# Next batch's x and h in memory of their own, z by token halves, h tiles 4 to 7 converted inside the first row-product steps

## The chip, the cores and the metric

The kernel runs on one core of a Trainium2 chip. The metric is the device time of one execution in microseconds (us), the median over runs. In this text PE is the matrix engine, DVE the vector engine, ACT the scalar engine, POOL the GpSimd engine, and SP the queue from which nearly all DMAs are issued.

## The reference

For each of 8 batches x[b] (1024 tokens by 512) goes through one graph layer:

```
h   = relu(layernorm(x))
z_l, z_g, v = h @ W_lang.T, h @ W_grav.T, h @ W_V.T
A_l = max(cosine similarity of the rows of z_l, 0), zero diagonal
A_g = exp(-|z_g[i] - z_g[j]|^2 / 2 sigma^2),        zero diagonal
K_l = A_l * adj / row sum;   K_g = A_g * adj / row sum
out = x + ((w K_l + (1 - w) K_g) @ v) @ W_O.T
```

W_O is folded into W_V at the start. adj is 1024 by 1024. The products are made in float16 pairs: every operand is split into a high and a low half, and each product is three passes (high high, high low, low high).

## The kernel before

Tokens come in T = 8 tiles of 128. A batch goes through four stages on PE.

1. `diag`: four pieces, the 16 diagonal 128x128 blocks of z z^T (language L and gravity G).
2. `v`: eight pieces, one for each token tile, 12 matmuls of 128x512 each. The product reads the tile of hT (h transposed).
3. `off`: 20 pieces, the upper triangle of both z z^T, kept in `tri`. The lower triangle is had by POOL copying columns of `tri` into `plane` (`split_planes`, L567), a DMA transpose to `planeT` (`transpose_planes`, L476) and ACT writing that into the rows (`merge_planes`, L720).
4. Row products: in steps s = 0 to 8. In step s PE makes the next batch's z pieces 2s and 2s+1 (`z_next`; z is made for batch b+1 while batch b's rows are multiplied), and then row s-1 of K times v (`aggregate`, L1149). For the row products DVE masks row s+2 (`mask`, L855 and L866, ending in the row weight wr, L875), mixes both kinds of weights (`combine`, L880) after ACT has scaled the language part (`scale_language`, L725), and row s+1 is split into high (ACT, `high_row`, L711) and low (DVE, `low_row`, L885). SP then transposes both halves by DMA into KT (`transposes`, L459).

In DVE's program a step of stage 4 is: low z(2s), mask L of row s+2, low z(2s+1), low_row(s+1), mask G of row s+2, combine(s+2), then the output of row s-1 (L984). In ACT's program it is: high z(2s), high z(2s+1), high_row(s+1), scale_language(s+2), merge_planes(s+3) for L and for G. The last batch has another order and is not touched by the change.

The next batch's h is made during stages 2 and 3: SP loads x tiles into `xl` (four slots, which are the memory of two of the three KT buffers, so the loads wait for this batch's first diagonal piece), DVE takes statistics (L771), POOL makes the layer norm's factors, ACT normalises (`make_h`, L601) and writes the high half (`high_h`, L610), DVE the low half (`low_h`, L763) into `hn` (the memory of kn), and SP transposes the tile into hT by DMA (`transpose_h`, L387). The table `order` puts h tile k behind v piece k+2, and tiles 6 and 7 behind off pieces 0 and 1. All eight must have landed before the first z piece of the next batch and before kn is written (`high_row`, step 0).

Pieces of diag, v, off and z use a ring of four PSUM banks, and a piece waits until the piece four before it has been read by DVE. z piece k is, by `z_tile`, kind k // 8, output part k % 4 and token half k // 4 % 2: first both token halves of L, then both of G.

Ahead of the first batch a head does the weights (pieces wo, vo, w0, w1), the first h, the first z, and three small pieces mx that spread a maximum over the partitions. The list `head` sets the order on all engines and the bank of each piece.

## Time and profile before

| | |
|---|---|
| median of 3 runs | 1259.3 us (1257.1 to 1260.07) |
| profiled execution | 1256.9 us, span 1255.0 us |
| PE busy | 1240.1 us (99%) |
| DVE busy | 824.3 us (66%) |
| ACT busy | 528.2 us (42%) |
| POOL busy | 276.4 us (22%) |
| chain that ended last | PE 88%, DVE 5%, DMA 2%, ACT 2%, issue 2% |
| granted TensorE clock | full in all slices |

PE works through nearly the whole span; what it does not work is less than 15 us. A change of the order on other engines can only take from that remainder, or add to it. Busy shares over the span hide the stages: within stage 4 DVE is busy for about eight tenths of the time or more in the first steps. A row of the timeline gives the start from the span's beginning, the duration, the engine, the line, what is written and read, and in square brackets the idle time of the engine before it with what ended it.

### The profile page before, as it was taken

The page shows a single profiled execution, that of the slowest core. Times are in us where ns is not written, and L with a number is a line of the kernel's source. Part 1 is how long each engine was busy: PE and PEld are TensorE (multiplying, and loading weights), DVE is VectorE, ACT ScalarE, POOL GpSimd, SP SyncE. Part 2 cuts the span into 40 slices and gives each one's busy share as a digit, 9 for nine tenths or more (in the row PEclk, how much of TensorE's full clock was granted, in tenths as well). Part 3 has the DMA queues.
Part 4 walks back from the last instruction along what each step waited for, and adds up shares of the span by engine and source line. Part 5 has one row for each costly group of instructions (what it writes and reads, how often), then busy time and mean ns, then how long its engine had stood idle before and what let it go on. Part 6 is the DMA issues. An engine that isn't in the chain of part 4 may idle for free.

```text
span 1255.0 us, 19606 instructions
## 1 busy us (share of the span) xinstructions
PE 1240.1 (99%) x7475; PEld 656.1 (52%) x7475; DVE 824.3 (66%) x2009; ACT 528.2 (42%) x769; POOL 276.4 (22%) x585
## 2 busy tenths in 40 slices
PE   7999999999999999999999999999999999999998
PEld 4465544655446554555446454465544655446653
DVE  5456776477754777457864678647876377763785
ACT  4334445244534345343462534524355244531331
POOL 3013231132402223032230313113222132400000
PEclk9999999999999999999999999999999999999999
DMA  6016478364874559653695637845478364971157
GB/s 252 1 34 139 89 182 184 108 151 97 196 177 119 121 111 206 153 145 76 139 205 164 120 82 164 192 133 139 89 171 198 99 144 101 201 180 61 51 114 189
DMA packets 337022, 171.76 MB, mean 137 GB/s; under 512 B 300960, under 2 KB 301088, under 8 KB 335904
## 3 DMA queue, kind: packets, MB, share of 16 engines
q1 hardware_dynamic: 336928, 170.51, 57.8%
q8 instruction: 59, 0.97, 0.3%
q14 instruction: 35, 0.29, 0.1%
HBM read 79.69 MB, written 16.84 MB: 77 GB/s over the span
## 4 chain that ended last, share of the span: by engine, by line
PE 88%; DVE 5%; issue 2%; DMA 2%; ACT 2%; SPq 0%; POOLq 0%; POOL 0%; ACTq 0%; DVEq 0%
PE bank L1011 66%; PE bank L1149 21%; DMA tri<-in_L_gnn_W_lang_dram 1%; DMA planeT<-plane 1%; ACT mask_g L720 1%; DVE mask_g L866 1%; ACT mask_l L720 0%; ACT mask_l L725 0%; PE bank L998 0%; DVE zT L757 0%; DVE mask_l L866 0%; DVE mask_g L855 0%; DMA adjm<-in_adj_dram 0%; DVE mask_l L855 0%; DVE xr L984 0%
## 5 line engine op out<-in xcount | busy, mean ns | idle before, releaser
L1011 PE MATMUL bank<-zT 128*128 128x128 f16 (+3 forms) x3456 | 380.2, 272 | 0.0
L1011 PE MATMUL bank<-hT,W 128*128 128x512 f16 x1536 | 341.6, 379 | 0.0
L1011 PEld LDWEIGHTS bank<-zT 128*128 128x128 f16 x3456 | 258.8, 98 | 123.6 <-DVE tri L916 0.3
L1149 PE MATMUL bank<-v,KT 128*128 128x512 f16 x1152 | 256.2, 379 | 0.3 <-DMA KT<-rows 0.3
L1011 PEld LDWEIGHTS bank<-hT,W 128*128 128x128 f16 x1536 | 150.1, 98 | 178.8 <-issue 0.6
L567 POOL COPY plane<-tri 128x256 uint16<-128x256 uint16 (+3 forms) x182 | 143.3, 823 | 258.6 <-DMA planeT<-plane 216.0
L1149 PEld LDWEIGHTS bank<-v,KT 128*128 128x128 f16 x1152 | 112.6, 98 | 135.8 <-issue 1.1
L725 ACT ACTIVATE mask_l<-mask_l,wr 128x1024 f32<-128x1024 f32 x64 | 73.4, 1147 | 231.3 <-DVE wr L875 231.3
L1011 PE MATMUL bank<-W,hT 128*128 128x512 f16 x768 | 168.4, 379 | 0.0
L757 DVE TENSOR_TENSOR zT<-bank,zT 128x512 f16<-128x512 f32 x128 | 87.3, 686 | 95.1 <-ACT zT L596 95.1
L880 DVE SCALAR_TENSOR_TENSOR mask_l<-mask_g,wr,mask_l 128x1024 f32<-128x1024 f32 x64 | 86.8, 1357 | 52.1 <-ACT mask_l L725 51.4
L1011 PEld LDWEIGHTS bank<-W,hT 128*128 128x128 f16 x768 | 74.8, 98 | 87.3
L916 DVE SCALAR_TENSOR_TENSOR tri<-bank,col,rows 128x512 f32<-128x512 f32 (+3 forms) x160 | 91.7, 586 | 40.1 <-PE bank L1011 39.6
L596 ACT ACTIVATE zT<-bank 128x512 f16<-128x512 f32 x128 | 70.1, 580 | 86.9 <-PE bank L1011 86.9
L552 POOL TENSOR_SCALAR_AFFINE_SELECT adjm<-adjm 128x128 f32<-128x128 f32 x64 | 27.5, 431 | 346.1 <-DMA adjm<-in_adj_dram 346.1
L734 ACT ACTIVATE tri<-tri,beta 128x1024 f32<-128x1024 f32 (+3 forms) x64 | 49.5, 774 | 115.9 <-DVE tri L916 115.8
L1149 PE MATMUL bank<-v,rows 128*128 128x512 f16 x384 | 85.5, 379 | 1.1 <-DVE xr L984 1.1
L984 DVE SCALAR_TENSOR_TENSOR xr<-bank,vun,xr 128x512 f32<-128x512 f32 x64 | 47.7, 745 | 56.4 <-PE bank L1149 43.6
L720 ACT ACTIVATE mask_l<-planeT 128x256 uint16<-128x256 uint16 (+6 forms) x49 | 65.9, 1346 | 26.2 <-DMA planeT<-plane 26.2
L757 DVE TENSOR_TENSOR v<-bank,v 128x512 f16<-128x512 f32 x64 | 43.9, 686 | 47.3 <-ACT v L596 47.3
L601 ACT ACTIVATE KT<-KT,ln 128x512 f32<-128x512 f32 x56 | 45.4, 812 | 63.3 <-POOL ln L539 62.6
L656 ACT ACTIVATE tri<-bank 128x128 f32<-128x128 f32 x128 | 25.1, 283 | 96.5 <-PE bank L1011 96.5
(96 smaller groups left out, 999.6 us busy)
## 6 DMA issues: line engine op xcount, KB each, us to landing
adjm<-in_adj_dram SPq DMA_DIRECT2D x64, 512.0 KB, 3.8
xr<-in_x_dram SPq DMA_DIRECT2D x64, 256.0 KB, 3.0
out_dram<-xr SPq DMA_DIRECT2D x64, 256.0 KB, 2.3
KT<-in_x_dram SPq DMA_DIRECT2D x56, 256.0 KB, 4.1
rows<-row_dram SPq DMA_DIRECT2D x8, 1024.0 KB, 5.5
v<-in_x_dram SPq DMA_DIRECT2D x4, 512.0 KB, 9.5
tri<-in_L_gnn_W_O_dram SPq DMA_DIRECT2D x4, 256.0 KB, 3.4
tri<-in_L_gnn_W_V_dram SPq DMA_DIRECT2D x4, 256.0 KB, 4.9
```

Of the source, the lines that this page charges most:

```text
L567: ins = nc.gpsimd.tensor_copy(planes_of(plane, m, i)[:, :, j:j + n, :], words)
L596: nc.scalar.activation(split_target(kind, k, HI), split_source(kind, where), ACT.Copy).then_inc(hi_ready[kind], 1)
L601: nc.scalar.activation(t, t, ACT.Relu, bias=ln[:, i, 3:4], scale=ln[:, i, 1:2]).then_inc(h_ready, 1)
L720: nc.scalar.activation(halves(masked(m, i)[:, 0:i * P].bitcast(U16).rearrange("p (j f) -> p j f", j=i)), planes_of(planeT, m, i), ACT.Copy ...
L725: nc.scalar.activation(masked(L, i), masked(L, i), ACT.Copy, scale=wr[:, i % 2, L:L + 1]).then_inc(lscaled, 1)
L734: nc.scalar.activation(t, t, ACT.Exp, scale=beta[:, 0:1]).then_inc(exp_ready, 1)
L757: nc.vector.tensor_tensor(split_target(kind, k, LO), split_source(kind, where), split_target(kind, k, HI), ALU.subtract).then_inc(lo_ready ...
L880: nc.vector.scalar_tensor_tensor(masked(L, i), masked(G, i), wr[:, i % 2, G:G + 1], masked(L, i), ALU.mult, ALU.add).then_inc(k_ready, 1)
L916: return nc.vector.scalar_tensor_tensor(tri_at(m, i, j, n), src, col[:, m, i:i + 1], rows[:, m, j * P:(j + n) * P], op, op)
L984: nc.vector.scalar_tensor_tensor(xr[:, i % 2, :], product_bank(i, last)[:, :], vun[:, 0:1], xr[:, i % 2, :], ALU.mult, ALU.add).then_inc(o ...
L1011: last = nc.tensor.matmul(dst, lhs(pl), rhs(pr), start=at == 0, stop=at == n - 1)
L1149: last = nc.tensor.matmul(product_bank(i, last_batch)[:, :], KT_of[i % KN][:, pl, j, :], v[:, pr, j, :], start=at == 0, stop=at == T * len ...
```

## The change

`xl` and `hn` get memory of their own. The loads of x no longer wait for the diagonal piece, and step 0's `high_row` no longer waits for the h transposes. z piece k becomes kind k // 4 % 2, part k % 4, token half k // 8: pieces 0 to 7 need only h tiles 0 to 3. In stages 2 and 3 only h tiles 0 to 3 are made (tile k behind v piece k+3); tiles 4 to 7 are converted and transposed in the row-product steps 0, 1 and 2 (one, one and two tiles). The statistics of tiles 6 and 7 move to off pieces 1 and 2. PE's z piece 8 waits for all eight tiles. SP writes the row of norms ahead of h tile 0's transpose. The head is written anew in the same sense.

```diff
-    H_BEHIND = 2
+    H_BEHIND = 3
+    H_LATE = {0: (4,), 1: (5,), 2: (6, 7)}
+    STATS_AT = {1: 6, 2: 7}
...
-    ROW_WRITE = 1
+    ROW_WRITE = 0
...
-        hn = kn[:, :, :].rearrange("p a n -> p (a n)").rearrange("p (i f) -> p i f", i=2)
-        xl = KT[:, :, :, :, :].rearrange("p a q j n -> p (a q j n)").bitcast(F32).rearrange("p (t d) -> p t d", t=XL)
+        hn = sb("hn", [P, 2, 2 * D], F16)
+        xl = sb("xl", [P, XL, D])
...
-        head = pieces("wo", range(KC), (4, 5, 6, 7)) + pieces("vo", (0, 1), (4, 5)) + pieces("mx", (0,), (6,)) + \
+        head = pieces("wo", range(KC), (4, 5, 6, 7)) + pieces("vo", (0, 1), (4, 5)) + pieces("mx", (0,), (7,)) + \
...
-            return k // (KC * HALF), k % KC, k // KC % HALF
+            return k // KC % 2, k % KC, k // (2 * KC)
...
-                    sp.wait_ge(full["diag"], nth(DG, b, 0))
                     for i in range(XL):
                         load_xl(b + 1, i)
-                    for i in range(T):
+                    for i in range(T // 2):
...
                     if not last and s + 3 < T:
                         transpose_planes(s + 3)
+                    if not last:
+                        for i in H_LATE.get(s, ()):
+                            transpose_h(b, i)
...
+            def convert_h(b, i):
+
+                high_h(b, i)
+                if i + 1 < T:
+                    make_h(b + 1, i + 1, xl[:, (i + 1) % XL, :])
...
                     if s + 1 < T and not last:
                         high_row(b, last, s + 1)
+                    if not last:
+                        for i in H_LATE.get(s, ()):
+                            convert_h(b, i)
                     if s + ahead < T:
                         scale_language(b, s + ahead)
...
-                if i == 0 and not last:
-
-                    for k in range(2):
-                        act.wait_ge(hT_landed[k], landed(b, T - 1))
...
                     if s + 1 < T and not last:
                         low_row(b, s + 1)
+                    if not last:
+                        for i in H_LATE.get(s, ()):
+                            low_h(b, i)
                     if s + ahead < T and not last:
                         mask(b, s + ahead, G, last)
                         combine(b, s + ahead)
...
-                        if k == 0:
+                        if k in (0, 2 * KC):
                             for j in range(2):
-                                pe.wait_ge(hT_landed[j], landed(b, T - 1))
+                                pe.wait_ge(hT_landed[j], landed(b, T // 2 - 1 if k == 0 else T - 1))
```

How the change moves instructions, at three places. First PE in the head. `bank<-ident,v` are transposes of h tiles (4 each), `bank<-mask_l,tri` the vo pieces (4 fp32 products each), `bank<-ident,wide` the mx pieces, `bank<-ident,tri` transposes of weights (w0 and w1), and `bank<-hT,W` z pieces of 12. Before, from the first mx piece:

```order
L998 MATMUL bank<-ident,wide 128x128
L998 MATMUL bank<-ident,v 128x128 x8
L1060 MATMUL bank<-mask_l,tri 128x512 x4
L998 MATMUL bank<-ident,v 128x128 x8
L1060 MATMUL bank<-mask_l,tri 128x512 x4
L1011 MATMUL bank<-hT,W 128x512 x12
L998 MATMUL bank<-ident,v 128x128 x4
L1011 MATMUL bank<-hT,W 128x512 x12
```

After:

```order
L1007 MATMUL bank<-ident,wide 128x128
L1007 MATMUL bank<-ident,v 128x128 x8
L1069 MATMUL bank<-mask_l,tri 128x512 x8
L1007 MATMUL bank<-ident,v 128x128 x8
L1020 MATMUL bank<-hT,W 128x512 x24
L1007 MATMUL bank<-ident,wide 128x128
L1007 MATMUL bank<-ident,tri 128x128 x8
L1020 MATMUL bank<-hT,W 128x512 x12
L1007 MATMUL bank<-ident,tri 128x128 x8
L1020 MATMUL bank<-hT,W 128x512 x12
L1007 MATMUL bank<-ident,v 128x128 x8
```

Both vo pieces now stand together ahead of h tiles 2 and 3, z pieces 0 and 1 follow each other, and h tiles 4 to 7 stand later, between later z pieces.

Second, DVE in row-product step 0 of a batch. The rows with `mask_l` as output are mask L, those with `mask_g` mask G, `zT` are low z, `rows<-mask_l,rows` is low_row(1), and the rows with `deg` belong to the row weight. Before:

```order
L757 TENSOR_TENSOR zT<-bank,zT 128x512
L855 SCALAR_TENSOR_TENSOR mask_l,part<-mask_l,adjm 128x256
L866 SCALAR_TENSOR_TENSOR mask_l,part<-tri,adjm 128x768
L757 TENSOR_TENSOR zT<-bank,zT 128x512
L885 TENSOR_TENSOR rows<-mask_l,rows 128x1024
L855 SCALAR_TENSOR_TENSOR mask_g,part<-mask_g,adjm 128x256
L866 SCALAR_TENSOR_TENSOR mask_g,part<-tri,adjm 128x768
L872 TENSOR_REDUCE deg<-part 128x2
```

After, where `hn<-xl,hn` is low_h of tile 4:

```order
L762 TENSOR_TENSOR zT<-bank,zT 128x512
L860 SCALAR_TENSOR_TENSOR mask_l,part<-mask_l,adjm 128x256
L871 SCALAR_TENSOR_TENSOR mask_l,part<-tri,adjm 128x768
L762 TENSOR_TENSOR zT<-bank,zT 128x512
L890 TENSOR_TENSOR rows<-mask_l,rows 128x1024
L768 TENSOR_TENSOR hn<-xl,hn 128x512
L860 SCALAR_TENSOR_TENSOR mask_g,part<-mask_g,adjm 128x256
L871 SCALAR_TENSOR_TENSOR mask_g,part<-tri,adjm 128x768
L877 TENSOR_REDUCE deg<-part 128x2
```

One row is new, between low_row(1) and mask G of row 2. In the same place of step 1 stands one such row, and in step 2 two of them.

Third, SP in steps 0 and 1. `planeT` is `transpose_planes`, `KT<-rows` the high and the low half of row 1, `adjm` the load of an adjacency row, `rows<-kn` row 2. Before:

```order
L476 DMA_TRANSPOSE planeT<-plane 128x12x128 [waits merged1,planes_ready]
L459 DMA_TRANSPOSE KT<-rows 128x8x128 [waits k_hi]
L459 DMA_TRANSPOSE KT<-rows 128x8x128 [waits k_split]
L417 DMA adjm<-in_adj_dram 128x1024 [waits wr_ready]
L476 DMA_TRANSPOSE planeT<-plane 128x16x128 [waits merged1,planes_ready]
L459 DMA_TRANSPOSE rows<-kn 128x8x128 [waits k_hi]
```

After:

```order
L475 DMA_TRANSPOSE planeT<-plane 128x12x128 [waits merged1,planes_ready]
L387 DMA_TRANSPOSE hT<-hn 128x8x128 [waits h_lo]
L458 DMA_TRANSPOSE KT<-rows 128x8x128 [waits k_hi]
L458 DMA_TRANSPOSE KT<-rows 128x8x128 [waits k_split]
L417 DMA adjm<-in_adj_dram 128x1024 [waits wr_ready]
L475 DMA_TRANSPOSE planeT<-plane 128x16x128 [waits merged1,planes_ready]
L387 DMA_TRANSPOSE hT<-hn 128x8x128 [waits h_lo]
L458 DMA_TRANSPOSE rows<-kn 128x8x128 [waits k_hi]
```

The transpose of h tile 4, which waits for its low half, now stands ahead of row 1's transposes in the one queue, tile 5's ahead of row 2's, and tiles 6 and 7 ahead of row 3's.

## Rows read from the trace of the kernel before

**Rows 1.** Page, part 1: busy time and share of each engine.

```profile
PE 1240.1 (99%) x7475; PEld 656.1 (52%) x7475; DVE 824.3 (66%) x2009; ACT 528.2 (42%) x769; POOL 276.4 (22%) x585
```

**Rows 2.** Waits of PE: engine, line, for what; total us, times, longest.

```profile
PE bank L998 <- DVE hT L757: 1.9, 2, 1.2
PE bank L998 <- DVE wall L801: 1.5, 1, 1.5
```

**Rows 3.** Timeline, PE, head: start, duration, what, idle before.

```profile
16.64 1.04 PE L998 MATMUL bank<-ident,v 128*128 128x128 f32 x8
18.07 3.70 PE L1060 MATMUL bank<-mask_l,tri 128*128 128x512 f32 x8 [0.39 <-DVE wall L801]
22.95 0.66 PE L998 MATMUL bank<-ident,v 128*128 128x128 f32 x4 [1.19 <-DVE hT L757]
...
24.84 3.60 PE L1060 MATMUL bank<-mask_l,tri 128*128 128x512 f32 x8
28.28 2.75 PE L1011 MATMUL bank<-hT,W 128*128 128x512 f16 x12
...
44.29 20.88 PE L1011 MATMUL bank<-hT,W 128*128 128x512 f16 x96
```

**Rows 4.** Timeline, DVE and ACT, head.

```profile
26.65 0.69 DVE L757 TENSOR_TENSOR hT<-bank,hT 128x512 f16<-128x512 f32 x1
...
28.48 0.60 ACT L624 ACTIVATE mask_g<-bank 128x512 f32<-128x512 f32 x1 [0.90 <-PE bank L1060]
```

**Rows 5.** Timeline, PE, row products of batch 1.

```profile
310.52 5.34 PE L1011 MATMUL bank<-hT,W 128*128 128x512 f16 x24
...
331.24 5.34 PE L1011 MATMUL bank<-hT,W 128*128 128x512 f16 x24
```

**Rows 6.** Timeline, DVE, steps 1 and 2 of batch 1.

```profile
310.82 0.69 DVE L757 TENSOR_TENSOR zT<-bank,zT 128x512 f16<-128x512 f32 x1 [1.02 <-ACT zT L596]
...
316.83 0.16 DVE L875 TENSOR_TENSOR wr<-deg,wk 128x2 f32<-128x2 f32 x1
318.21 1.28 DVE L880 SCALAR_TENSOR_TENSOR mask_l<-mask_g,wr,mask_l 128x1024 f32<-128x1024 f32 x1 [1.22 <-ACT mask_l L725]
...
323.51 1.21 DVE L885 TENSOR_TENSOR rows<-mask_l,rows 128x1024 f16<-128x1024 f32 x1
```

**Rows 7.** Timeline, ACT, same stretch.

```profile
317.03 1.15 ACT L725 ACTIVATE mask_l<-mask_l,wr 128x1024 f32<-128x1024 f32 x1 [4.81 <-DVE wr L875]
...
320.49 1.05 ACT L596 ACTIVATE zT<-bank 128x512 f16<-128x512 f32 x2
```

**Rows 8.** Groups by line and form: low_h; busy, mean ns, idle before.

```profile
L763 DVE TENSOR_TENSOR kn<-KT,kn 128x512 f16<-128x512 f32 x56 | 38.3, 685 | 15.3 <-ACT kn L610 15.2
```

**Rows 9.** Timeline, POOL and DVE, step 0 of batch 1.

```profile
300.92 0.95 DVE L866 SCALAR_TENSOR_TENSOR mask_l<-tri,adjm 128x768 f32<-128x768 f32 x1
302.47 3.23 POOL L567 COPY plane<-tri 128x1024 uint16<-128x1024 uint16 x2 [13.05 <-DMA planeT<-plane]
304.73 1.78 DVE L866 SCALAR_TENSOR_TENSOR mask_g<-tri,adjm 128x768 f32<-128x768 f32 x1
```

**Rows 10.** Timeline, SP, one row's two KT transposes, batch 1.

```profile
324.65 2.61 SPq L459 DMA_TRANSPOSE KT<-rows  x2
```

**Rows 11.** Batch 0, row 7: low KT transpose issued, its landing, PE.

```profile
218.58 1.27 SPq L459 DMA_TRANSPOSE KT<-rows  x1
...
DMA to landing us min/median/max: 3.1/3.1/3.1
...
221.81 5.34 PE L1149 MATMUL bank<-v,KT 128*128 128x512 f16 x24 [0.28 <-DMA KT<-rows]
```

**Rows 12.** The same of batch 6, the last of the seven.

```profile
1121.64 1.27 SPq L459 DMA_TRANSPOSE KT<-rows  x1
...
DMA to landing us min/median/max: 3.0/3.0/3.0
...
1127.02 3.19 PE L1149 MATMUL bank<-v,KT 128*128 128x512 f16 x14
```

More of the change, by code:

```diff
@@ L104, in order @@
                 seq.append(("v", k))
-                if k >= H_BEHIND:
+                if 0 <= k - H_BEHIND < T // 2:
                     seq.append(("h", k - H_BEHIND))
@@ L108, in order @@
             seq.append(("off", k))
-            if not last and k < H_BEHIND:
-                seq.append(("h", T - H_BEHIND + k))
         return seq + [("v", k) for k in range(early, T)]
@@ L139, in gnn_kernel @@
     assert HALF == 2 and ZT == 2 * T and T % HB == 0 and RAW1_AT < OFF
-    assert (len(order(False)) - T + ZT) % PM == 0 and (KC, T) == (4, 8)
+    assert (len(order(False)) - T // 2 + ZT) % PM == 0 and (KC, T) == (4, 8)
     with ExitStack() as ctx:
@@ L308, in pieces @@
             return [((kind, k), n) for k, n in zip(ks, banks)]
-        head = pieces("wo", range(KC), (4, 5, 6, 7)) + pieces("vo", (0, 1), (4, 5)) + pieces("mx", (0,), (6,)) + \
-            pieces("w0", range(KC), (0, 1, 2, 3)) + pieces("h", (0, 1), (4, 5)) + pieces("vo", (2,), (6,)) + \
-            pieces("h", (2, 3), (4, 5)) + pieces("vo", (3,), (7,)) + \
-            [piece for k in range(KC - 1) for piece in pieces("z", (k,), (k,)) + pieces("h", (4 + k,), (4 + k,))] + \
-            pieces("z", (KC - 1,), (KC - 1,)) + pieces("mx", (1,), (7,)) + pieces("h", (T - 1,), (7,)) + pieces("w1", range(KC), (4, 5, 6, 7)) + \
-            pieces("z", range(KC, 3 * KC), (0, 1, 2, 3) * 2) + pieces("mx", (2,), (4,)) + pieces("z", range(3 * KC, ZT), (0, 1, 2, 3))
+        head = pieces("wo", range(KC), (4, 5, 6, 7)) + pieces("vo", (0, 1), (4, 5)) + pieces("mx", (0,), (7,)) + \
+            pieces("w0", range(KC), (0, 1, 2, 3)) + pieces("h", (0, 1), (4, 5)) + pieces("vo", (2, 3), (6, 7)) + pieces("h", (2, 3), (4, 5)) + \
+            pieces("z", (0, 1), (0, 1)) + pieces("mx", (1,), (6,)) + pieces("w1", (0, 1), (7, 4)) + pieces("z", (2,), (2,)) + \
+            pieces("w1", (2, 3), (5, 6)) + pieces("z", (3,), (3,)) + pieces("h", (4, 5), (7, 4)) + pieces("z", (4,), (0,)) + \
+            pieces("h", (6,), (5,)) + pieces("z", (5,), (1,)) + pieces("h", (7,), (6,)) + pieces("z", range(6, 3 * KC), (2, 3, 0, 1, 2, 3)) + \
+            pieces("mx", (2,), (4,)) + pieces("z", range(3 * KC, ZT), (0, 1, 2, 3))
         first = [piece for piece, n in head]
@@ L671, in batch @@
                     if kind == "h":
-                        high_h(b, k)
-                        if k + 1 < T:
-                            make_h(b + 1, k + 1, xl[:, (k + 1) % XL, :])
+                        convert_h(b, k)
                     if kind == "off" and ends_row(k):
@@ L943, in batch @@
                         ins.then_inc(off_done, 1)
+                        if k in STATS_AT and not last:
+                            statistics(STATS_AT[k], b)
                         if k in MASK_AT:
@@ L951, in batch @@
                         low_h(b, k)
[L952 to L953 removed]
+                        statistics(k + 2, b)
                 if not last:
```

11 lines of the change are left out of this document (4 added, 7 removed).

## The prediction

> **What bounds the kernel now.** I read the page first. PE is busy for 1240.1 of 1255.0 us [rows 1], so at most about 15 us can be won, and only where PE stands idle. The waits of PE say where. The head waits for DVE twice for an h tile (1.9 us together) and once for the maximum of a weight (1.5 us) [rows 2]; the rest is the first weight load, which the change leaves, and the last batch, which it leaves as well. In the seven batches before the last PE hardly waits at all.
>
> So the next question is not what is won but what is near to being late. The timeline of PE and SP gives the answer for row 7 of a batch, the last row product. In batch 0 the low half of KT is issued at 218.58, lands 3.1 us later at 221.7, and PE starts at 221.81 after 0.28 us of idleness [rows 11]. In batch 6 the issue is at 1121.64, the landing 3.0 us later at 1124.7, and PE starts at 1127.02 by itself [rows 12]. These are the first and the last of seven; read likewise, landing comes ahead of PE's start by 0.14, 1.60, 0.27, 0.48, 0.68, 1.73 and 2.33 us. The 0.14 of batch 0 is what passes between a landing and a start that waits for it, so the real slack is 0.14 less in each: 0, 1.46, 0.13, 0.34, 0.54, 1.59, 2.19.
>
> What makes KT late there? DVE and ACT run a loop by themselves in the row products. In step 1 of batch 1 DVE ends the row weight at 316.99 [rows 6]; ACT starts its scaling at 317.03 after 4.81 us of waiting for it [rows 7]; its merges follow, and its high z at 320.49 with no idle time ahead [rows 7], though these z pieces were done on PE at 310.52 + 5.34 = 315.86 [rows 5]. DVE waits for that high z (in the step before, 1.02 us), and for the scaled row (1.22 us) [rows 6], and then goes through its step to the next row weight. No link of it waits for PE, so what is put on DVE between low z and the row weight is added to every later row of the batch.
>
> **Part by part: the head.** mx 0 gets the bank of vo 3, not of vo 2, so vo 2 starts at once behind h tile 1, at about 17.5 (16.64 plus eight transposes of 0.11), not at 18.07. Each vo takes 3.44 (24.84 to 28.28) [rows 3]. With vo 3 right behind, h tiles 2 and 3 are transposed at about 24.4 to 25.3; their banks are free by then. What is late next is the conversion of these two tiles. Before, the low half of tile 3 starts at 26.65 and ends at 27.34 on DVE [rows 4]. Now the copy of vo 3 (0.60, a little under 0.5 in the sequence) stands ahead of it on ACT [rows 4], so it ends at about 27.8, and z 0 starts there, not at 28.28: 0.4 us won. Behind it, from z 0 to z 4 before is 44.29 - 28.28 = 16.0 us [rows 3]. The work in it is four z pieces of 12 x 0.216 = 2.59 (0.216 from 20.88 for 96 [rows 3]), four h tiles of 0.44, mx of 0.11 and 16 weight transposes of 0.11, 14.0 together. In the new order every bank is free when PE comes: the weights' low halves are needed for z 4 only after z 3 and two h tiles, and the chain of the maximum lies beside z 2. So 2.0 us go. Head: 2.4 us won. From both sides: not under 0.4 (if the wait for the maximum only moves), not over 4.9 (all waits of [rows 2] with the 0.39 [rows 3] and the slow restarts behind them).
>
> **Stages 1 to 3.** Four conversions of 0.685 [rows 8] leave DVE, and the loads come earlier. PE waits for DVE there only once in the program, for 0.2 us in batch 0. Worth 0.2, at least 0. The new queue order on SP (row of norms first) waits for v piece 3; nothing urgent is behind it. The cover is PE's ring of four banks, some 7 us of pieces.
>
> **Steps 0 to 2.** ACT gets high_h and make_h, 0.62 and 0.81, between high_row and its scaling, where it waits for 4.81 us in step 1 [rows 7]: nothing, also with two tiles in step 2 (2.1 us). DVE gets low_h, 0.685 long [rows 8], 0.6 from start to start as its ops overlap (310.82 to the next at 311.43), between low_row and mask G: 0.6 in step 0, 0.6 in step 1, 1.2 in step 2. By the loop above that is 2.4 us for the rows from 4 on. Nothing takes it back, since z waits for ACT and not for PE. Behind the row weight are queued the scaling, the merges and high z on ACT, then SP's plane transposes, all moved alike.
>
> Row 7 then lands 2.4 later, and PE waits for 2.4 less the slack: 2.40, 0.94, 2.27, 2.06, 1.86, 0.81, 0.21, together 10.6 us.
>
> The second new wait is z 8's, for h tile 7. In batch 1 low_row(3) ends at 323.51 + 1.21 = 324.72 [rows 6]; 1.2 of delay from steps 0 and 1 and 0.6 for tile 6's low half make 326.5; two transposes take 2.61 to issue [rows 10] and the last lands 1.85 later (3.1 less 1.27 [rows 11]): 331.0. PE comes to z 8 at 331.24 [rows 5]. By the same rule the seven batches are late by 1.05, -0.2, -0.1, 1.1, 1.1, 1.1 and -0.2. A wait of PE at z 8 is not added to that at row 7, because PE is then later there too; the larger of both counts. That changes only batch 5 (1.06 for 0.81). Sum: 10.8 us lost. SP's row transposes behind the h transposes move by 3 to 5 us in rows 1 to 3, where KT landed 9.0, 8.4 and over 5.2 us early: enough, but by little for row 3.
>
> From both sides: not under 0, if DVE has the time after all; and above, 3.6 more. The price for above comes from the port between DVE and POOL. Mask G of row 2 takes 1.78 where POOL copies at the same time, and the same size without a copy takes 0.95 [rows 9]. Batches 1, 2 and 6 now escape such a meeting in step 1, the other four do not and run 1.2 us later from there on. A shift of 0.6 may put these three into it too: 3 x 1.2 = 3.6. I take little of it.
>
> The Trainium skill (SBUF — State Buffer, Who interferes with whom) says that a DVE instruction with two SBUF inputs and a GpSimd instruction that reads SBUF exclude each other for a whole instruction. The trace agrees, with 1.78 against 0.95 for two such inputs. low_h has two SBUF inputs, so by that rule it meets the copies in step 0 as mask G does, and costs its 0.6 in full there or more; without the rule it could slip into the time in which mask G waits anyway, and step 0 would cost nothing (1.8 in place of 2.4 a batch).
>
> **Sum.** 1256.9 (the profiled execution, span 1255.0) - 2.4 - 0.2 + 10.8 = 1265.1. The median of the runs lies 2.4 above that execution, so 1267.5; with a small part of the 3.6 I say 1268.
>
> **Rivals.**
> A. Covered: the 2.4 us on DVE are taken back, and only the head's gain stays. How: low_h runs while POOL's copies would have stopped mask G, in steps 0 to 2. For it: the copies do lie there [rows 9]. Against: one of these steps in most batches has a clear DVE, and in step 2 it is two ops. It decides from 0.14 to 2.2 us of slack, so even half of the delay would be seen. Price: 1259.3 - 2.6 = 1256.7, faster by just 0.2%.
> B. Half: 1.2 us of delay a batch. The slack leaves 1.2, 0, 1.07, 0.86, 0.66, 0, 0 = 3.8 lost, 2.6 won: 1260.5, no change that counts.
> C. The meetings: 3.6 more, 1271.
> D. SP's queue: h tiles 6 and 7 wait behind the plane transpose and then hold up row 3 by over 5 us; z 8 and row 3 become the wait, some 2 to 3 us in each of seven batches. 14 to 21 lost, 1271 to 1278. For it: the margin at z 8 is about nothing. Against: these are waits in the place of row 7's, not beside them.
> E. The head's gain fails and the rest goes as forecast: 1270.
>
> **How the numbers follow.** The forecast with C and E, which differ from it by little: 0.60 (C 0.15 and E 0.05 of it). D 0.13. B 0.13. A 0.10, and 0.04 for something unseen on the fast side. A change under 0.2% (2.5 us) can hardly be told from none here. A falls on both sides of that bound: faster 0.11. Same: the rest of A and nearly all of B, 0.16. Slower: 0.73. The range goes from 1256.5 (A) to 1274 (C and half of D). The forecast's own range is 1263 to 1272.
>
> **What would show it.** Right: PE waits for KT (L1149, a DMA) in nearly every batch but the last, 0.2 to 2.5 us each at rows 6 or 7; some waits for hT ahead of z 8; DVE's row weights of rows 4 to 7 come 2.4 us later after the batch's first z; the first diagonal piece starts at about 73, not 75.5. Wrong: no waits of PE at L1149, or row weights that come as early as before; then A holds. If PE waits mostly at z 8, with over 2 us each, D holds.

## The result, and the profile after

The changed kernel takes 1274.64 us (median of 4 runs, 1272.71 to 1276.66) against 1258.86 us before (median of 4, 1257.10 to 1260.07). The ratio is 1.0128, with a 95% interval of 1.0114 to 1.0141: slower by 16 us. The forecast was 1268, in a range that ended at 1274, so the result lies just above it. The four runs stand in two pairs, at 1272.7 and 1272.9 and at 1276.4 and 1276.7; what parts them isn't known. The profiled execution is of the lower pair: 1272.85 us, with a span of 1271.1, against 1256.9 and 1255.0.

First the busy times of the page after, which answer to [rows 1]:

```profile
PE 1244.3 (98%) x7475; PEld 655.9 (52%) x7475; DVE 828.0 (65%) x2009; ACT 527.3 (41%) x769; POOL 268.4 (21%) x585
```

The counts of instructions are the same on every engine. PE's busy time is 4.2 us longer. Of this 1.7 lies in the head, where some matmuls are slower, and most of the rest is how busy time is counted: a matmul's row is 0.38 us long and the next starts 0.216 after it, so the last one ahead of each wait counts 0.16 more. What is left of the 16.1 us is idle time of PE. DVE has 3.7 us more for the same instructions. The waits of PE after (for what; total us, times, longest) answer to [rows 2]:

```profile
PE bank L1020 <- issue: 6.8, 5, 2.5
PE bank L1157 <- DMA KT<-rows: 6.7, 7, 1.1
PE bank L1007 <- DMA tri<-in_L_gnn_W_O_dram: 3.7, 1, 3.7
PE bank L1157 <- DMA KT<-kn: 3.6, 6, 1.0
```

The waits for DVE's hT and wall in the head are gone. In their place stand 10.3 us of waits for KT, in thirteen places (one of them, 0.6, in the last batch), and 6.8 us ahead of z pieces (L1020), of which 2.5 lie in the head and 4.3 at z 8 of four batches. "Issue" there means that the profile names no releaser; the instruction waits for h tiles that a DMA delivers. Where these waits lie, in the timeline of PE (start, duration, what, idle before), batch 0 first, then batch 6; they answer to [rows 11, 12]:

```profile
180.88 5.34 PE L1020 MATMUL bank<-hT,W 128*128 128x512 f16 x24 [1.13 <-issue]
...
215.01 5.34 PE L1157 MATMUL bank<-v,KT 128*128 128x512 f16 x24 [0.30 <-DMA KT<-kn]
223.93 5.34 PE L1157 MATMUL bank<-v,KT 128*128 128x512 f16 x24 [0.98 <-DMA KT<-rows]
...
1134.08 5.34 PE L1157 MATMUL bank<-v,KT 128*128 128x512 f16 x24 [0.86 <-DMA KT<-kn]
1143.09 5.34 PE L1157 MATMUL bank<-v,KT 128*128 128x512 f16 x24 [1.08 <-DMA KT<-rows]
```

These are z 8, row 6 and row 7 of batch 0, and rows 6 and 7 of batch 6. I measured each batch from its first z piece in the row products, and what PE stood idle in it. The page's list has only idle times of some length; counted from the start of one piece to that of the next, the seven batches before the last lose 2.90, 0.84, 1.44, 1.80, 2.68, 3.65 and 3.54 us, 16.9 together. Before it was 0.4. So the seven batches lost 16.4, and the head and the rest of the program gave back 0.13 and 0.2 of it: 16.1.

The head's rows, which answer to [rows 3]:

```profile
17.25 1.04 PE L1007 MATMUL bank<-ident,v 128*128 128x128 f32 x8
18.13 7.03 PE L1069 MATMUL bank<-mask_l,tri 128*128 128x512 f32 x16
25.00 1.04 PE L1007 MATMUL bank<-ident,v 128*128 128x128 f32 x8
28.50 7.03 PE L1020 MATMUL bank<-hT,W 128*128 128x512 f16 x24 [2.47 <-issue]
...
75.34 8.87 PE L1020 MATMUL bank<-zT 128*128 128x128 f16 x156
```

vo 2 and vo 3 run as one piece of work, tiles 2 and 3 follow at 25.00, and z 0 starts at 28.50, not at the 27.8 of the forecast. The first two z pieces (24 matmuls) take 7.03 us here, where 24 of them take 5.34 in the rows above. The first diagonal piece, the last row, starts at 75.34. In the timeline of the kernel before it was this:

```profile
75.47 8.71 PE L1011 MATMUL bank<-zT 128*128 128x128 f16 x153
```

So of the head's 2.4 us the profile shows 0.13. Why is in the windows (stretch, busy us of PE, PEld, DVE, ACT, POOL with their counts, PEclk, DMA share, GB/s). After:

```profile
25.00:28.50 3.50, 1.03 (x9) 0.82 (x8) 2.17 (x7) 2.97 (x5) 1.91 (x8) 1.00 0.71 274
28.50:34.00 5.50, 5.50 (x18) 2.19 (x19) 3.77 (x6) 0.60 (x1) 2.44 (x11) 0.69 0.10 37
```

and the second stretch of the kernel before:

```profile
28.50:34.00 5.50, 5.50 (x29) 2.86 (x28) 3.35 (x4) 2.36 (x4) 1.56 (x6) 1.00 0.02 4
```

PE is busy in all 5.50 us of both, but after it gets 18 matmuls done and before 29. The granted clock is 0.69 against 1.00: for a part of the stretch it was at the lower of its two levels, some 1.2 us after PE had started again from 2.47 us of idle time. It wasn't so at once: the first six z matmuls stand 0.215 us apart, and the eight behind them, from 29.84 on, 0.427. The same stretch in parts:

```profile
28.50:29.70 1.20, 1.20 (x6) 0.58 (x7) 1.16 (x4) 0.00 (x0) 0.96 (x6) 1.00 0.34 131
29.70:33.10 3.40, 3.40 (x10) 1.22 (x8) 1.92 (x2) 0.45 (x1) 1.48 (x6) 0.51 0.05 13
```

The Trainium skill (TensorE: Matmul & The Clock Gate, Part 1: The HAM clock gate) says that the clock knows two levels only, 1.2 and 2.4 GHz, and the trace agrees: 0.427 is twice 0.216 to within 2%. The eight matmuls cost 8 x 0.21, some 1.7 us.

### The profile page after: what moved, and what is told of

Its sections match the earlier page's. It is cut to its first block, busy times and chain, and to the rows that moved or that the text cites. A ratio compares the mean times of both kernels' runs of the same rounds, so it can differ in the third digit from the quotient of the medians.

```text
span 1271.1 us, 19622 instructions
## 1 busy us (share of the span) xinstructions
PE 1244.3 (98%) x7475; PEld 655.9 (52%) x7475; DVE 828.0 (65%) x2009; ACT 527.3 (41%) x769; POOL 268.4 (21%) x585
## 4 chain that ended last, share of the span: by engine, by line
PE 47%; issue 20%; DVE 13%; DMA 7%; POOL 6%; ACT 6%; SPq 1%; POOLq 0%; ACTq 0%; DVEq 0%
PE bank L1020 40%; POOL plane L569 5%; PE bank L1157 5%; DMA planeT<-plane 4%; ACT mask_g L725 2%; DMA KT<-rows 2%; ACT mask_l L725 2%; DVE mask_g L860 1%; DVE mask_l L860 1%; DVE zT L762 1%; DVE mask_g L871 1%; PE bank L1069 1%; DMA out_dram<-xr 1%; PE bank L1007 1%; DVE kn L890 1%
## 5 line engine op out<-in xcount | busy, mean ns | idle before, releaser
L1020 PE MATMUL bank<-zT 128*128 128x128 f16 (+3 forms) x3456 | 380.1, 272 | 0.0
L1020 PE MATMUL bank<-hT,W 128*128 128x512 f16 x1536 | 343.4, 380 | 6.8 <-issue 6.8
L1020 PEld LDWEIGHTS bank<-zT 128*128 128x128 f16 x3456 | 258.8, 98 | 123.3
L1157 PE MATMUL bank<-v,KT 128*128 128x512 f16 x1152 | 256.3, 379 | 10.3 <-DMA KT<-rows 6.7
L1020 PEld LDWEIGHTS bank<-hT,W 128*128 128x128 f16 x1536 | 149.9, 98 | 187.5 <-issue 12.1
L569 POOL COPY plane<-tri 128x256 uint16<-128x256 uint16 (+3 forms) x182 | 140.4, 807 | 208.8 <-DMA planeT<-plane 183.7
L1020 PE MATMUL bank<-W,hT 128*128 128x512 f16 x768 | 168.4, 379 | 0.0
L1020 PEld LDWEIGHTS bank<-W,hT 128*128 128x128 f16 x768 | 74.8, 98 | 87.2
L725 ACT ACTIVATE mask_g<-planeT 128x256 uint16<-128x256 uint16 (+6 forms) x49 | 65.2, 1330 | 0.0
```

The source lines that it names most:

```text
L569: ins = nc.gpsimd.tensor_copy(planes_of(plane, m, i)[:, :, j:j + n, :], words)
L725: nc.scalar.activation(halves(masked(m, i)[:, 0:i * P].bitcast(U16).rearrange("p (j f) -> p j f", j=i)), planes_of(planeT, m, i), ACT.Copy ...
L1020: last = nc.tensor.matmul(dst, lhs(pl), rhs(pr), start=at == 0, stop=at == n - 1)
L1157: last = nc.tensor.matmul(product_bank(i, last_batch)[:, :], KT_of[i % KN][:, pl, j, :], v[:, pr, j, :], start=at == 0, stop=at == T * len ...
```

## The experiments

Three questions were open. Is the loss in the late conversions alone? Does the loop of DVE and ACT make it, as forecast, or the DMA queue, or the meetings with POOL? And what became of the head's gain? In what follows "the loop's end" is the end of low_row(7) on DVE, in us after the batch's first z piece, as a mean over the seven batches before the last; it is worked out from the timelines. Before it was 71.82, after 75.24: 3.4 later, and not 2.4. DVE's stretch up to there can be added up as work and waiting. Of the 3.4 us, 2.5 are work: the four conversions take 3.3 a batch, as some of them meet copies, and the other instructions 0.8 less. The other 0.9 is DVE's waiting for ACT's high z, 8.6 us a batch and not 7.7. (For one execution of each kernel, as all loop's ends here.)

**Without the late conversions.** Own memory, z by halves and the new head stay, but all eight h tiles are converted and transposed in stages 2 and 3.

```diff
-    H_LATE = {0: (4,), 1: (5,), 2: (6, 7)}
-    STATS_AT = {1: 6, 2: 7}
+    H_LATE = {}
+    STATS_AT = {}
...
-                if 0 <= k - H_BEHIND < T // 2:
+                if 0 <= k - H_BEHIND:
                     seq.append(("h", k - H_BEHIND))
         for k in range(OFF):
             seq.append(("off", k))
+            if not last and k < H_BEHIND:
+                seq.append(("h", T - H_BEHIND + k))
...
-                    for i in range(T // 2):
+                    for i in range(T):
```

> The changed kernel (memory of their own, z by token halves, the new head), but all eight h tiles are converted in stages 2 and 3 again. Theory (the conversions in the row-product steps lengthen the loop of DVE and ACT, and PE waits for KT): the waits for KT and ahead of z 8 are gone, the low half of row 7 is ready about 3.4 us earlier after the batch's first z, as in the kernel before, and the time is that of before within 2 us (1257 to 1260). Rival (the new memory, the order of z or the queue order costs the time): it stays at 1270 or more.

Measured: 1255.93 us (median of 10) against 1257.71, ratio 0.9983 (0.9974 to 0.9992). The loop's end is at 71.63, and PE waits for nothing in the seven batches. Its waits:

```profile
PE bank L1010 <- DMA tri<-in_L_gnn_W_O_dram: 3.7, 1, 3.7
PE bank L1023 <- issue: 2.5, 1, 2.5
PE bank L1010 <- DVE mask_l L868: 1.5, 2, 1.3
PE bank L1010 <- DVE v L764: 0.8, 1, 0.8
PE bank L1160 <- DMA KT<-kn: 0.7, 1, 0.7
```

The 2.5 is the head's idle time again, and the 0.7 for KT lies in the last batch. So everything but the late conversions is worth 2 us of gain, and the late conversions alone cost 1.0128 - 0.9983 = 0.0145 of 1258, 18 us.

**Late conversions, but where DVE waits anyway.** low_h stands behind the row weight, where DVE waits 1.22 us for ACT's scaling [rows 6]; the tiles come in pairs, in steps 0 and 1.

```diff
-    H_LATE = {0: (4,), 1: (5,), 2: (6, 7)}
+    H_LATE = {0: (4, 5), 1: (6, 7)}
...
-                    if not last:
-                        for i in H_LATE.get(s, ()):
-                            low_h(b, i)
                     if s + ahead < T and not last:
                         mask(b, s + ahead, G, last)
+                    if not last:
+                        for i in H_LATE.get(s, ()):
+                            low_h(b, i)
+                    if s + ahead < T and not last:
                         combine(b, s + ahead)
...
                         load_adj(b, s + 3)
+                    if not last:
+                        for i in H_LATE.get(s - 1, ()):
+                            transpose_h(b, i)
```

> The changed kernel with the late low halves moved on DVE from ahead of mask G to behind the row weight, where DVE waits 1.2 us for ACT's scaling; tiles 4 and 5 in step 0, 6 and 7 in step 1, their transposes on SP one step later behind that step's row transposes. Theory (a link of the loop is lengthened by what stands in it, not by what stands in a gap of it): row weights as early as in the kernel before, no waits of PE ahead of z 8, KT waits under 1 us a batch, 1257 to 1262. Rival (DVE's total load or the extra DMA transposes in these steps cost the time, wherever they stand): over 1268.

Measured: 1255.68 us (median of 10, 1255.04 to 1256.46), ratio 0.9981 (0.9971 to 0.9990). The loop's end is at 71.23, earlier than before, and PE waits for nothing in the seven batches. DVE's timeline in step 1 of batch 1:

```profile
316.07 0.16 DVE L880 TENSOR_TENSOR wr<-deg,wk 128x2 f32<-128x2 f32 x1
316.15 2.33 DVE L768 TENSOR_TENSOR hn<-xl,hn 128x512 f16<-128x512 f32 x2
318.41 1.27 DVE L885 SCALAR_TENSOR_TENSOR mask_l<-mask_g,wr,mask_l 128x1024 f32<-128x1024 f32 x1
```

and the same place of the changed kernel, where low_h stands ahead of mask G and everything behind it moves:

```profile
317.10 0.69 DVE L768 TENSOR_TENSOR hn<-xl,hn 128x512 f16<-128x512 f32 x1
317.70 0.56 DVE L860 SCALAR_TENSOR_TENSOR mask_g<-mask_g,adjm 128x384 f32<-128x384 f32 x1
...
318.18 0.83 DVE L871 SCALAR_TENSOR_TENSOR mask_g<-tri,adjm 128x640 f32<-128x640 f32 x1
...
320.16 0.16 DVE L880 TENSOR_TENSOR wr<-deg,wk 128x2 f32<-128x2 f32 x1
```

The two conversions take 2.33 us and not the 1.37 of two times 0.685 [rows 8], but the row weight is already out at 316.07, and at 320.16 in the changed kernel. DVE's waits for ACT's scaling fall from 7.3 to 4.9 us a batch, so the work lies in that gap. The same four conversions cost 18 us in one place and nothing in the other. Two more things differ, though: they stand in steps 0 and 1 and not 0 to 2, and their transposes come a step later, behind that step's row transposes. What each of these is worth by itself wasn't tried. This kernel is faster than both, by 0.2% against the kernel before.

**The late conversions' low halves twice.** Each late low_h is also done into memory that nobody reads.

```diff
                         for i in H_LATE.get(s, ()):
+                            dve.wait_ge(hi_ready["h"], nth(T, b + 1, i))
+                            nc.vector.tensor_tensor(twice[:, i % 3, :], xl[:, i % XL, :], hn_part(i, HI), ALU.subtract)
                             low_h(b, i)
```

> The changed kernel with every late low half written twice by DVE, once more into a scratch tile: 0.6 us more at each of the four places. Theory (what is put there is added to every later row of the batch, and the slack of the kernel before is used up): row 7's low half 2.4 us later than in the changed kernel, 7 x 2.4 = 17 us more, 1289 to 1294. Rival (meetings of DVE and POOL take up shifts, so the loop does not follow): under 1284.

Measured: 1294.97 us (median of 4), ratio 1.0291 (1.0270 to 1.0312), 20 us over the changed kernel. The loop's end moves by another 3.2, to 78.44, where 2.4 was expected. But PE now waits at another place, where the first row is that of the waits and the second z 8 of batch 1 in PE's timeline:

```profile
PE bank L1023 <- issue: 25.1, 8, 3.7
```

```profile
338.37 6.90 PE L1023 MATMUL bank<-hT,W 128*128 128x512 f16 x24 [3.71 <-issue]
```

and the window of its start:

```profile
338.30:341.40 3.10, 3.03 (x8) 1.11 (x9) 1.88 (x3) 2.98 (x3) 0.00 (x0) 0.50 1.21 268
```

z 8 waits 3 to 3.9 us in six of the seven batches and 2 in the last of them. Behind five of these waits its first matmuls run at a granted clock of 0.50, and in batch 1 24 of them take 6.90 us and not 5.34. Behind the others the clock stays up, as in batch 5:

```profile
967.77 5.34 PE L1023 MATMUL bank<-hT,W 128*128 128x512 f16 x24 [3.54 <-issue]
```

That DVE's added work lengthens the loop holds, by somewhat more than the work's own size. The total came out a little above the 1289 to 1294 expected, and the matmuls at the lower clock are a part of it.

**Memory only.** The kernel before, with x and h in their own memory and the two waits for it taken out.

```diff
-        hn = kn[:, :, :].rearrange("p a n -> p (a n)").rearrange("p (i f) -> p i f", i=2)
+        hn = sb("hn", [P, 2, 2 * D], F16)
...
-                    sp.wait_ge(full["diag"], nth(DG, b, 0))
...
-                if i == 0 and not last:
-
-                    for k in range(2):
-                        act.wait_ge(hT_landed[k], landed(b, T - 1))
```

> The kernel before, and only x and h get memory of their own (with the two waits that this makes needless taken out). Theory: the loads come earlier, the loop in the row products does not change, PE was not waiting for any of it: as before within 1 us, low half of row 7 at 71 to 73.5 us from the batch's first z. Rival (the freed waits shift meetings of DVE and POOL): row 7 moved by over 1 us on the mean.

Measured: 1258.32 us (median of 10), ratio 1.0000 (0.9990 to 1.0009), the loop's end at 71.60. The memory does nothing by itself.

**POOL's copies left out, in both kernels.** The copies into the planes become tiny fills (and the whole plane is filled with zeros once, at the start).

```diff
-                    ins = nc.gpsimd.tensor_copy(planes_of(plane, m, i)[:, :, j:j + n, :], words)
+                    ins = nc.gpsimd.memset(planes_of(plane, m, i)[:, :, j:j + 1, 0:1], 0.0)
```

> The kernel before without POOL's copies of tri into plane: each copy is a tiny memset that waits and signals as the copy did, so the lower triangle is left out of the result. Theory (DVE and POOL keep each other off a port): mask G of row 2 takes 0.41 and 0.95 in place of 1.26 and 1.78, and low_row(7) ends at the same time after the batch's first z in all seven batches, within 0.3, while with copies it spreads over 2.6 us.

> The changed kernel without POOL's copies, in the same way as e4_before_no_copies (the lower triangle is left out). Theory: against e4_before_no_copies low_row(7) ends later by just the four low halves, 2.4 us (2.3 to 2.6), in every batch; with copies the mean was 3.4, and the 1.0 between them is the meetings of DVE and POOL. Rival (SP's queue order or the extra DMAs lengthen the loop): 3 or more also without copies.

Measured, each in one execution: before without the copies 1257.76 us, the loop's end at 68.00 (67.77 to 68.62, six of seven batches within 0.25); the changed kernel without them 1256.30, at 72.50. Mask G of row 2 takes 0.42 and 0.95 in batch 1, as expected, against the 1.78 of [rows 9] for its second part. So POOL's copies cost 3.8 us of DVE's loop a batch before, on the mean (71.82 to 68.00). PE doesn't feel it there, as it is the bound all the same. But it uses up the slack: with the copies left out the changed kernel loses nothing against the kernel before, though its loop is the longer by 4.5. The 16 us need both, the late conversions and a loop that the copies have brought near to its limit. Without any meeting the change costs 4.5 us a batch of the loop, and not the 2.3 to 2.6 expected; the rival's "3 or more" is what came. Something else is lengthened. ACT's waits for the transposed planes to land stand out: 0.08 us a batch in the first of the two and 1.76 in the second. So the DMAs were the next suspect.

**Late h transposes made small.** As the last kernel, and as the changed kernel with its copies, but for tiles 4 to 7 a DMA of 16 columns stands for the transposes.

```diff
+                if i < T // 2:
                     sp.dma_start_transpose(hT[:, :, :, i * P:(i + 1) * P].rearrange("p a c n -> p (a c) n"),
                                            hn[:, i % 2, :]).then_inc(hT_landed[i % 2], 16)
+                else:
+                    sp.dma_start(hT[:, 0, 0, i * P:i * P + 16], hn[:, i % 2, 0:16]).then_inc(hT_landed[i % 2], 16)
```

> e5_after_no_copies, and the transposes of the late h tiles 4 to 7 are replaced by a DMA of 16 columns with the same wait and the same signal (lower triangle and these tiles of h are left out of the result). Theory of two shares (four low halves on DVE, and the rest by DMA work that makes planeT land late): ACT's wait for planeT in the row products goes from 1.8 us a batch to under 0.4, and low_row(7) ends 2.4 to 2.8 us later than in e4_before_no_copies, not 4.5. Rival (the rest is a longer chain on the engines, not DMA work): still 4 or more.

> The changed kernel with POOL's copies as they are, and the late h transposes replaced by a DMA of 16 columns (these tiles of h are left out of the result). Theory of two shares: the wait at z 8 is gone, as the small DMA lands earlier; low_row(7) ends 2.4 to 3.0 us later than before the change (3.4 in the changed kernel), PE's waits in the seven batches come to 10 to 13 us (16.9), 1267 to 1271. Rival (DVE's low halves and their meetings with POOL are all): low_row(7) 3.2 or more later, 1272 to 1275.

Measured without copies: 1256.29 us in one execution, the loop's end at 70.92; in the four batches in which ACT doesn't wait for planes it is 70.31 to 70.38. That is 2.5 over the 67.9 of the kernel before without copies (six batches of seven). So DVE's own share is the forecast's 2.4, and the transposes add 1.6 (72.50 to 70.92). The expectation held for these four batches only: over all seven the loop's end is 2.9 later and not 2.4 to 2.8, and ACT still waits 0.50 us a batch and not under 0.4, as planes land late in the other three. A pair of rows from DVE's timelines shows the undisturbed case, low_row(7) of batch 5, first of before without copies (batch's first z at 899.36) and then of this kernel (at 898.13):

```profile
966.00 1.22 DVE L887 TENSOR_TENSOR rows<-mask_l,rows 128x1024 f16<-128x1024 f32 x1
```

```profile
967.29 1.22 DVE L895 TENSOR_TENSOR rows<-mask_l,rows 128x1024 f16<-128x1024 f32 x1
```

They end 67.86 and 70.38 us after the batch's first z.

With the copies the miss came. I expected the small DMAs to give back time. Measured: 1277.51 us (median of 4), ratio 1.0150 (1.0133 to 1.0167), the loop's end at 75.88, 0.6 later than in the changed kernel. PE loses 21.8 us in the seven batches, where 10 to 13 were expected. Its waits:

```profile
PE bank L1160 <- DMA KT<-rows: 8.5, 7, 1.5
PE bank L1160 <- DMA KT<-kn: 7.2, 9, 1.2
```

The wait at z 8 is gone (tile 7 is there at 35.1, z 8 due at 36.3), and ACT's wait for planes has gone from 0.64 to 0.13 us a batch. But up to the loop's end DVE now works 58.9 us a batch, against 57.5 in the changed kernel, for the same instructions. The rows of POOL and DVE in steps 1 and 2 of batch 1 show why:

```profile
317.37 3.70 POOL L572 COPY plane<-tri 128x1024 uint16<-128x1024 uint16 x4 [1.98 <-DMA planeT<-plane]
...
329.94 4.32 POOL L572 COPY plane<-tri 128x1024 uint16<-128x1024 uint16 x6 [4.03 <-DMA planeT<-plane]
```

```profile
317.50 1.39 DVE L863 SCALAR_TENSOR_TENSOR mask_g<-mask_g,adjm 128x384 f32<-128x384 f32 x1
...
330.00 1.52 DVE L863 SCALAR_TENSOR_TENSOR mask_g<-mask_g,adjm 128x512 f32<-128x512 f32 x1
```

In the changed kernel POOL's copies start a little later, and the first of these masks is just through:

```profile
318.47 3.11 POOL L569 COPY plane<-tri 128x1024 uint16<-128x1024 uint16 x4 [2.67 <-DMA planeT<-plane]
...
330.53 4.38 POOL L569 COPY plane<-tri 128x1024 uint16<-128x1024 uint16 x6 [2.30 <-DMA planeT<-plane]
```

The mask of 128x384 takes 0.56 there, in the row above that starts at 317.70, and 1.39 here. POOL waits for the DMAs of the planes before it copies. Here less load on the DMAs went with copies that come earlier, into DVE's masks. So the two costs can't be taken apart by adding them. How much later the loop ends than the kernel before (with or without copies alike):

| | late transposes in full | made small |
|---|---|---|
| with POOL's copies | 3.4 | 4.1 |
| without | 4.5 | 2.9 |

The one with neither is nearest to the 2.4. What stands above it is 0.5 to 2.1 us, and which of the two, late planes or meetings, carries it changes from one kernel to the next. With the small DMAs and the copies DVE's work has grown by 3.9 us against the kernel before and its wait for ACT by 0.2, so there it is meetings. In the changed kernel the work has grown by 2.5 and the wait by 0.9, so on the mean what stands above the 2.4 is nearly all the wait for ACT. Meetings are not absent: row 4 is already 3.1 later, with no wait of ACT for planes ahead of it, where 2.4 was forecast; but by row 7 DVE's work has grown by no more than 2.5. Of the 0.9, 0.5 is ACT's longer waiting for planes; the rest stays open. Nor do the four transposes cost this wherever they stand: in the kernel with low_h in the gap, where they are issued a step later, ACT waits 0.77 us a batch for planes, and the loop's end is earlier than before.

**The head's gap filled.** 20 transposes of the identity into z 0's own bank, ahead of it.

```diff
                 if kind == "z":
+                    if k == 0:
+                        for q in range(20):
+                            transpose(where[:, 0:P], ident[:, :])
```

> The changed kernel with 20 more transposes of the identity on PE ahead of z 0 of the head, into z 0's bank, where PE waits 2.5 us for h tile 3. Theory (the idle stretch lowers the granted clock, and the first z matmuls run at half speed for 1.6 us): the granted clock stays at 1.0, these matmuls take 0.216 from start to start, the first diagonal piece starts 1.6 us earlier than in the changed kernel, about 1273 for 1274.6. Rival (the half clock comes from something else, as the fp32 work or chance): no change of the first diagonal piece.

Measured: 1269.17 us (median of 4), ratio 1.0090 (1.0073 to 1.0107). Timeline of PE, and the window behind:

```profile
26.82 2.35 PE L1007 MATMUL bank<-ident 128*128 128x128 f32 x20
29.42 5.35 PE L1020 MATMUL bank<-hT,W 128*128 128x512 f16 x24 [0.25 <-DVE hT L762]
```

```profile
28.50:34.00 5.50, 5.25 (x29) 2.54 (x27) 4.68 (x10) 1.22 (x2) 2.97 (x12) 1.00 0.03 12
```

The clock is 1.00 and the 24 z matmuls take 5.35 us and not 7.03. In this execution z 0 came 0.9 us later, as a weight of the head landed about 1 us late, and still the first diagonal piece starts at 74.58, 0.76 earlier. So the low clock costs what the rows say, 1.7 us. That it was the filled gap that kept the clock up isn't shown by this one execution, as the kernel with low_h twice kept it up behind the same idle time unfilled (below). The whole gain is larger, 0.0038 of 1258 or 4.8 us. The batches of this execution wait 15.4 us and not 16.9, which is 1.4 of it; what makes the rest isn't settled.

**The gap conversions with vo 3 behind h tiles 2 and 3.** The kernel with low_h in DVE's gap, and in the head the order of before for vo 3, so that PE has work where it stood idle for 2.47 us.

```diff
-            ... pieces("vo", (2, 3), (6, 7)) + pieces("h", (2, 3), (4, 5)) + \
+            ... pieces("vo", (2,), (6,)) + pieces("h", (2, 3), (4, 5)) + pieces("vo", (3,), (7,)) + \
```

> The kernel of the run e3_low_h_in_gap, and in the head vo 3 behind h tiles 2 and 3 instead of ahead of them (its bank is still the one mx 0 leaves), so that PE has work while these tiles are converted. Theory: z 0 of the head starts as late as before the change (28.3), but no idle stretch of 2.5 us stands ahead of it and the z matmuls run at 0.216; first diagonal piece at 73.4 to 74 where DMAs come as in before; 1.0 to 1.6 us less than e3_low_h_in_gap, 1253.5 to 1255, faster than before by 0.25 to 0.4%. Rival (the half clock is not tied to that idle stretch): as e3_low_h_in_gap, 1255.7.

Measured: 1255.40 us (median of 10), ratio 0.9980 (0.9971 to 0.9989): as without it, which is the rival's figure; the 1.0 to 1.6 us of the theory didn't come. Two rows of PE's timeline and a window:

```profile
22.59 0.66 PE L1008 MATMUL bank<-ident,v 128*128 128x128 f32 x4 [1.55 <-DVE hT L762]
...
24.87 4.89 PE L1070 MATMUL bank<-mask_l,tri 128*128 128x512 f32 x8
```

```profile
25.00:28.50 3.50, 3.50 (x7) 1.47 (x6) 3.27 (x9) 2.07 (x3) 2.89 (x12) 0.65 0.79 309
```

The idle time is now 1.55 and 0.74 us ahead of the tiles, and the low clock falls on vo 3: its 8 matmuls take 4.89 us, where they take 3.60 in [rows 3].

**The twelve heads side by side.** Such a stretch is no property of the new order. The kernel with its own memory only has the head of before, and its profile shows a clock of 0.62 from 25.0 to 29.0; its first diagonal piece starts at 78.53. The kernel with low_h twice has the new head, and keeps the full clock behind the same idle time ahead of z 0:

```profile
28.02 5.34 PE L1023 MATMUL bank<-hT,W 128*128 128x512 f16 x24 [2.47 <-issue]
```

The kernel with the gap conversions does so too, but has its slow stretch at the first 16 matmuls of the head, which take 7.10 in the kernel before:

```profile
8.01 9.23 PE L1070 MATMUL bank<-mask_l,tri 128*128 128x512 f32 x16
```

Eight of the twelve profiled executions have a clock under 1.00 between 24 and 36 us, of either order, and the kernel before and the one with low_h twice run the whole head at full speed from 7 us on. These two are the ones to compare: the first diagonal piece starts at 75.47 in the one and at 73.17 in the other, 2.3 us earlier. Over all profiles the means say nearly the same: 75.47, 78.53 and 77.02 in the old order (77.0), and 75.34, 75.61, 75.33, 75.38, 74.58 (the filled gap), 73.17, 75.80 and 75.16 in the new one (75.0); the kernel with vo 3 moved, 74.75, has an order of its own. With three profiles in the old order, 3 us apart, this is a weak figure. And the kernel without late conversions gains 2 us in its runs.

## Why the prediction failed, and where it was right

**The bound and the mechanism: right.** PE was the bound, what is put on DVE between low z and the row weight delayed every later row, and PE then waited for KT at rows 6 and 7 and for tile 7 at z 8. The kernels without late conversions and with them in DVE's gap show it: no wait for KT and no loss. The 2.4 us for DVE's work hold too, with 2.5 measured where neither copies nor transposes disturb. The rule for PE's loss fits in each batch. Undisturbed, PE comes to row 7 at 77.70 after the batch's first z (batch 6, [rows 12]), and less the 0.14 from a landing to a start KT must be there at 77.56. It landed at 80.46, 78.44, 79.01, 79.36, 80.24, 81.21 and 81.11. The differences are the seven losses above to within 0.04.

**The term that failed: "Row 7 then lands 2.4 later ... together 10.6 us".** It lands 3.25 later on the mean (79.98 against 76.73 after the batch's first z piece). With the slack of the forecast, 6.25 in all seven, 7 x 3.25 - 6.25 = 16.5, and 16.9 was measured. The slack and the rule were right; the term was too small by 0.85 a batch, and since all slack was already spent, each of these tenths counted in full: 7 x 0.85 = 6.0 of the 6.1 us between 10.8 and 16.9. The step of the prediction that failed stands behind the 2.4: "Behind the row weight are queued the scaling, the merges and high z on ACT, then SP's plane transposes, all moved alike." They did not all move alike. On the mean of the seven batches DVE's work grew by 2.5 us, near the forecast in sum, though in part by luck: the conversions took 3.3, and other instructions met fewer copies and took 0.8 less. And DVE waited 0.9 us longer for ACT's high z, of which 0.5 is that ACT waits for planes 0.64 us a batch and not 0.12; the other 0.4 stays open. Without copies, the late transposes made small take 1.6 us off the loop, so the transposes that SP issues in these steps are a source of such waits. That had no price in the sum, although I had counted the moved transposes on SP's queue. I asked only what they delay there, and not what they do to the DMAs behind. Rival C, priced from above at 3.6 and taken in by "little of it", is in the trace on the way: the row weights of rows 4 to 7 come 3.1, 2.8, 3.3 and 3.4 us later and not 2.4, and at row 4 ACT has not waited for planes yet. By row 7 DVE's work has grown by no more than its 2.5.

**A second look at rival C.** By [rows 9] a meeting costs 0.83, and I counted only mask G of row 2. Without copies the loop of before is 3.8 us shorter, so there are some four or five such meetings in each batch, and a shift of the loop can change each of them. low_h can meet one as well. In step 0 of batch 1 it does, beside a copy that runs from 304.53:

```profile
304.53 3.54 POOL L569 COPY plane<-tri 128x1024 uint16<-128x1024 uint16 x2 [13.00 <-DMA planeT<-plane]
```

```profile
305.65 1.53 DVE L768 TENSOR_TENSOR hn<-xl,hn 128x512 f16<-128x512 f32 x1
...
307.10 1.25 DVE L860 SCALAR_TENSOR_TENSOR mask_g<-mask_g,adjm 128x256 f32<-128x256 f32 x1
```

1.53 and not 0.69, as the rule that was cited has it (the Trainium skill, SBUF — State Buffer, Who interferes with whom). The forecast used that rule only for why step 0 costs its 0.6 in full; it says as well that the conversion is one more thing that a copy can hold up.

**z 8: right in size, mixed in place.** Tile 7 landed at 37.47, 36.20, 36.18, 36.17, 37.46, 37.30 and 37.44 after the batch's first z piece, and z 8 was due at 36.26. The forecast had two classes, on time by 0.1 to 0.2 and late by 1.1; both came, in batches 0, 4, 5 and 6 late and not in 0, 3, 4 and 5. The waits are 1.1 to 1.3 us. Taking the larger of the two counts was right: with the delay at row 7 a z 8 wait adds nothing, as batch 0's total of 2.90 shows, which is all in its row 7 (80.46 less 77.56). Rival D, z 8 as the place of 2 to 3 us, came only in the kernel with low_h twice.

**The head: right on the mean, not in the profile.** "z 0 starts there, not at 28.28" failed: z 0 started at 28.50, since vo 2 began at 18.13 and not at 17.5, with the piece of the maximum 0.6 late, and the low clock took 1.7 more. But such stretches come in most executions of either order. With the full clock in both z 0 comes at 28.02 and the first diagonal piece 2.3 us earlier, against 2.4 forecast; over all profiles it is 2.0. Rival E ("the head's gain fails") would have been the reading of the one profile, and is wrong for the runs.

**Memory and stages 1 to 3: right.** Nothing, and some tenths.

By the runs' medians: 1258.9, less 2.1 for all but the late conversions, plus 18 for them. By the forecast: less 2.6, plus 10.8. The range ended at 1274, with C and half of D as its upper end. Neither is what came on top.

## What to carry to other kernels

Where two engines run a loop beside the one that bounds the kernel, look for the slack once, and then for where in the loop one of them waits for the other. Work put there was free here; the same work a few instructions earlier cost 18 us. And once the slack is spent, price the disturbances of such a move too (DMAs that land later, meetings of two engines that shift), since each tenth counts once per pass: here they came to a third more on top of the work itself.

A gain in a stretch where TensorE restarts from idle time is not read from a single profile: in the eight profiles with this head the first diagonal piece starts at 73.17 to 75.80, for a gain of 2.

## What the runs showed of the hardware

- Behind idle times of 2.5 us in the head, or of 1.55 and 0.74 with short work between, TensorE's granted clock fell to its lower level in some executions and not in others. In the changed kernel it fell some 1.2 us after the restart, for eight matmuls 0.427 us apart. Behind waits of 2.9 to 3.7 us at z 8 it was at 0.50 in five batches, and at 1.00 in a sixth behind 3.54 us. With the waits of about 1.1 us in the changed kernel the pieces behind take their 5.34 us, so the clock stays up.
- A tiny instruction is held up by POOL's copies as the long ones are, though it has one input only. The 128x2 maximum in step 1 of batch 1 lies beside the copy from 318.47:

```profile
319.24 0.68 DVE L878 TENSOR_SCALAR deg<-deg 128x2 f32<-128x2 f32 x1
```

Its neighbours of the same size take 0.16 and 0.17 us. In the changed kernel this instruction takes 0.17 in all 37 places clear of a copy, and 0.39 to 1.03 in the 27 beside one.
- Fewer bytes on the DMA queues did not make the kernel faster: 1.0150 (1.0133 to 1.0167) against 1.0128 (1.0114 to 1.0141). In the profile the copies of POOL, which waits for these DMAs, then start earlier and beside DVE's masks, and DVE works 1.4 us a batch longer.
